# An attention kernel with a depthwise convolution: value products in three parts, uneven shares of the projection, and other tiles for evictions, swaps and rotations

## The diff under test

Each value product is cut into three parts (3, 3 and 2 of its 8 blocks of keys), issued at three consecutive tiles; the last group's stays whole. The projection's 108 matmuls, six at each of 18 tiles before, are given out by the table `SHARE` (0 to 9 per tile); the last step of an image keeps six per tile. An eviction of `pj` stands behind the exponent of the tile in which its group ends. The first swap goes from tile 8 to 5, the second from behind the 16th tile to tile 10; the second rotation's three VectorE pieces go from tiles 13, 14, 15 to 12, 13, 15, GpSimd's part and ScalarE's rounding move with them. VectorE's first two taps leave tile 0, GpSimd adds VectorE's sum of taps last instead of twelfth, and ScalarE copies the spread reciprocals out at other places in its list.

```diff
 DVE_TAPS = TAPS - POOL_TAPS
-DW_AT = POOL_TAPS - 2
+DW_AT = POOL_TAPS
 LAG = 2
...
 LATE = 7
+SLOTS = NQ + LAG + 1
 GROUPS = 32
...
 FREE = 1
+UNITS = 18
+VALUE_PARTS = ((0, 3), (3, 6), (6, NK))
+SHARE = (9, 9, 9, 9, 9, 9, 6, 6, 6, 9, 5, 4, 4, 6, 0, 0, 4, 4, 0)
+SHARE_LAST = (0,) * LATE + (6,) * 12
+GROUP_END = {sum(SHARE[:i + 1]) // UNITS - 1: i for i in range(SLOTS) if SHARE[i] and sum(SHARE[:i + 1]) % UNITS == 0}
+INVERSE_AT = {9: 0, 13: 1, 17: 2, 19: 3}
+GROUP_END_LAST = {a: LATE + 3 * a + 2 for a in range(4)}
...
             def step(t, b, j, jn, first, last):
-                late = LATE if last else 0
                 x_tile = lambda buf: buf[:].rearrange("p a n -> p (a n)")
...
                         sp.dma_start(w_sb[:, 2], w_scr[jn, :, 2]).then_inc(s_wv, 16)
-                    if i == 8 + late:
+                    if i == (14 if last else 5):
                         swap(t + 1, 0)
+                    if i == 10 and not last:
+                        swap(t + 1, 1)
+                        weights_kq(t + 1, j + 2)
                 if last:
...
                     residual(b, 1)
-                swap(t + 1, 1)
-                weights_kq(t + 1, j + 2)
+                    swap(t + 1, 1)
+                    weights_kq(t + 1, j + 2)
                 sp.wait_ge(s_s, t * NQ + NQ)
...
                     for n in range(2):
-                        if k == (10 if last else 5 + 6 * n) and not (last and n == 1):
+                        if k == (10 if last else 5 + 5 * n) and not (last and n == 1):
                             rotate_sin(t + 1, n)
...
-                late = LATE if last else 0
+                ends = GROUP_END_LAST if last else GROUP_END
                 own_biases(t + 1, jn)
                 for i in range(NQ + 5):
-                    for a in range(6):
-                        if i == 3 * a + 3 + late and not (last and a > 3):
-                            copy_out(t + 1, a)
-                    for n in range(2):
-                        if i == 9 + 6 * n + late and not (last and n == 1):
-                            rotated_high(t + 1, n)
+                    if i in INVERSE_AT:
+                        inverse_out(INVERSE_AT[i])
                     if LAG <= i < NQ + LAG:
                         turned_out(i - LAG)
-                    if i >= LAG + 5 and (i - LAG - 5) % NG == 0:
-                        inverse_out((i - LAG - 5) // NG)
                     if i < NQ:
...
                                              bias=neg_max[:, i:i + 1], accum_out=rowsum[:, i:i + 1]).then_inc(s_exp, 1)
+                    for a in ends:
+                        if i == ends[a]:
+                            copy_out(t + 1, a)
+                    for n in range(1 if last else 2):
+                        if i == (18 if last else 9 + 5 * n):
+                            rotated_high(t + 1, n)
                     if i == 2 and not first:
...
                 act.wait_ge(s_pev, t * 6 + 12)
+                act.wait_ge(s_mul, t * POOL_TAPS + POOL_TAPS)
                 pad(t)
...
-                def values(g):
-                    pe.wait_ge(s_ev, t * NQ + NG * (g + 1) + FREE)
-                    pe.wait_ge(s_att, t * NG + g + FREE)
-                    for k in range(NK):
+                def values(g, k_first, k_stop):
+                    if k_first == 0:
+                        pe.wait_ge(s_ev, t * NQ + NG * (g + 1) + FREE)
+                        pe.wait_ge(s_att, t * NG + g + FREE)
+                    for k in range(k_first, k_stop):
                         for h in range(2):
...
                                              p_turned[:, g % 2, h, k, :], start=(k == 0), stop=(k == NK - 1))
+                    if k_stop < NK:
+                        return
                     pe.wait_ge(s_rec, t * NG + (g + 1))
...
                 late = LATE if last else 0
-                for i in range(NQ + LAG + 1):
+                share = SHARE_LAST if last else SHARE
+                for i in range(SLOTS):
                     if i < NQ:
...
                         pe.wait_ge(g.xlo_ok, (b + 1) * NT + 2 * (i - late + 1))
-                    if i == 12 and not last:
+                    if i == 9 and not last:
                         pe.wait_ge(s_wv, t * 16 + 32)
-                    start = (i - late) * PER // 3
-                    here = late <= i < late + (12 if last else 18)
-                    if i >= LAG + 4 and (i - LAG - 4) % NG == 0:
-                        values((i - LAG - 4) // NG)
-                    if here:
-                        project(t + 1, start, start + PER // 3)
+                    if i == NQ + LAG:
+                        values(NG - 1, 0, NK)
+                    elif i >= LAG + NG and (i - LAG) % NG < 3:
+                        values((i - LAG - NG) // NG, *VALUE_PARTS[(i - LAG) % NG])
+                    project(t + 1, sum(share[:i]), sum(share[:i + 1]))
                 if last:
...
-                late = LATE if last else 0
                 nc.vector.tensor_copy(dw_cols[:], cols[:, j, :]).then_inc(s_cols, 1)
...
                         inverse((i - LAG - 3) // NG)
-                    if i >= LAG + 6 and (i - LAG - 6) % NG == 0:
-                        attended((i - LAG - 6) // NG)
                     if i < NQ:
...
                                                        op1=ALU.min, accum_out=neg_max[:, i:i + 1]).then_inc(s_min, 1)
+                    if i in INVERSE_AT:
+                        attended(INVERSE_AT[i])
                     if last and i == 3:
...
                             g.low(dve, b + 1, c)
-                        taps({0: 1, 2: 1, 3: 1, 4: 1, 8: 1, 9: 2, 10: 1, 11: 1, 12: 1, 13: 1}.get(i, 0))
+                        taps({2: 1, 3: 1, 4: 1, 9: 2, 10: 1, 11: 1, 12: 1, 13: 1, 14: 1, 15: 1}.get(i, 0))
                     else:
-                        taps({0: 2, 2: 1, 3: 1, 4: 1, 5: 1, 6: 1, 8: 1, 9: 1, 11: 1, 12: 1}.get(i, 0))
+                        taps({2: 1, 3: 1, 4: 1, 5: 1, 6: 1, 9: 1, 11: 1, 14: 1, 16: 2, 17: 1}.get(i, 0))
                         if i == 17:
...
                     for n in range(1 if last else 2):
-                        if i == 7 + 6 * n + late:
+                        if i == (16 if last else 7 + 5 * n):
                             rotate_cos(t + 1, n)
-                        if i == 8 + 6 * n + late:
+                        if i == (17 if last else 8 + 5 * n):
                             rotate_sum(t + 1, n)
-                        if i == 10 + 5 * n + late:
+                        if i == (19 if last else 10 + 5 * n):
                             rotated_low(t + 1, n)
...
                     output_low(t, j)
+                dve.wait_ge(s_dw, t * DVE_TAPS + DVE_TAPS)
                 value_out(t + 1)
```

## The program it belongs to

```
x: (8, 32, 32, 768); 12 heads of 64; mask: (12, 1024, 1024)
h = groupnorm(x)                                  # 32 groups
q = h @ wq.T + bq;  k = (h @ wk.T + bk) / 8;  v = h @ wv.T + bv
lepe = depthwise_conv_5x5(v) + lepe_b
qr, kr = (t * cos + rotate_every_two(t) * sin for t in (q, k))
attn = softmax(qr @ kr.T + mask)                  # per image and head, 1024 x 1024
out = x + (concat_heads(attn @ v) + lepe) @ wo.T + bo
```

## Where the time went without the edit

| | |
|---|---|
| median of three runs | 4463.99 us (4454.4 to 4476.3) |
| profiled execution: time, span | 4464.34 us, 4462.7 us |
| mean granted TensorE clock | 0.974 of full speed |
| busy: TensorE, VectorE, ScalarE, GpSimd | 88%, 66%, 66%, 50% of the span |
| chain that ended last | TensorE 49%, issue 18%, ScalarE 13%, GpSimd 9%, VectorE 7% |
| projection matmul waiting for an eviction of `kq`, of `v_sb` | 199.7 us, 42.9 us in all |
| transposes waiting for `p_turned` | 183.3 us in all |
| mean of one: turn-out (L599), exponent (L638), tap product (L613) on ScalarE | 1022, 1118, 1173 ns |

### Profiler output for the unedited kernel

How to read it: one execution, slowest core, us unless ns; L and a number is a source line. 1 busy time by engine, 2 the same in 40 slices (tenths; PEclk the granted TensorE clock), 3 DMA queues, 4 the chain that set the end, 5 groups by cost and what they waited for, 6 DMA issues and landing times.

```text
span 4462.7 us, 75141 instructions
## 1 busy us (share of the span) xinstructions
PE 3906.8 (88%) x24632; PEld 2305.1 (52%) x24632; DVE 2941.2 (66%) x3300; ACT 2941.6 (66%) x3947; POOL 2221.1 (50%) x972
## 2 busy tenths in 40 slices
PE   3988898888988989898898988888898888988888
PEld 1555545555455554555545555455554555455554
DVE  4767747677477764677656766577656776477673
ACT  3777747677477774677656766577656777577673
POOL 2555535555355563555534555355553555445553
PEclk9999999999999999999999999999999999999999
DMA  7545544545445444544454454544545455354453
GB/s 265 173 153 167 173 151 149 158 165 176 144 156 163 152 162 162 160 165 154 157 168 160 152 161 155 167 159 145 175 144 171 157 158 189 124 177 145 157 189 111
DMA packets 223008, 721.89 MB, mean 162 GB/s; under 512 B 31168, under 2 KB 31424, under 8 KB 218560
## 3 DMA queue, kind: packets, MB, share of 16 engines
q1 hardware_dynamic: 213952, 684.41, 46.7%
q0 software_dynamic: 8832, 34.61, 2.0%
HBM read 555.84 MB, written 34.60 MB: 132 GB/s over the span
## 4 chain that ended last, share of the span: by engine, by line
PE 49%; issue 18%; ACT 13%; POOL 9%; DVE 7%; DVEq 1%; ACTq 0%; DMA 0%; POOLq 0%; SPq 0%
PE pj L692 14%; PE pv L744 10%; PE ps L798 8%; PE pt L735 8%; PE ps L727 6%; POOL dw_all L533 6%; ACT prob L638 4%; DVE kq L826 4%; POOL kq_swap L505 3%; ACT tap L613 3%; ACT p_turned L599 3%; ACT kq L565 1%; DVE ps L902 1%; PE pv L750 1%; PE ps L704 1%
## 5 line engine op out<-in xcount | busy, mean ns | idle before, releaser
L533 POOL TENSOR_TENSOR dw_all<-dw_all,tap 128x1024 f32<-128x1024 f32 x576 | 1434.4, 2490 | 906.2 <-ACT tap L613 897.6
L692 PE MATMUL pj<-xraw,w_sb 128*128 128x512 f16 x5292 | 1321.1, 388 | 285.9 <-ACT kq L565 199.7
L902 DVE CUSTOM_DVE_ANT_0 ps<-ps,mask_sb 128x1024 f32<-128x1024 f32 x768 | 939.4, 1223 | 431.6 <-PE ps L727 407.8
L638 ACT ACTIVATE prob<-ps,neg_max 128x1024 f32<-128x1024 f32 x768 | 858.4, 1118 | 373.5 <-DVE neg_max L902 372.3
L599 ACT ACTIVATE p_turned<-pt 128x1024 f32<-128x1024 f32 x768 | 785.0, 1022 | 417.7 <-PE pt L735 417.6
L735 PE MATMUL pt<-ident,prob 128*128 128x128 f32 x6144 | 837.3, 281 | 185.7 <-ACT p_turned L599 183.3
L865 DVE SCALAR_TENSOR_TENSOR dw<-v_pad,dw_cols,dw 128x1024 f32<-128x1024 f32 x480 | 943.2, 1965 | 1.7
L735 PEld LDWEIGHTS pt<-ident,prob 128*128 128x128 f32 x6144 | 737.3, 146 | 389.1 <-issue 282.5
L692 PEld LDWEIGHTS pj<-xraw,w_sb 128*128 128x128 f16 x5292 | 498.9, 100 | 838.8 <-ACT kq L565 237.4
L613 ACT ACTIVATE tap<-v_pad,dw_cols 128x1024 f32<-128x1024 f32 x672 | 788.2, 1173 | 0.1
L744 PE MATMUL pv<-p_turned,v_nat 128*64 128x256 f32 x6144 | 711.1, 384 | 0.0
(11 more groups left out here) (70 smaller groups left out, 2593.5 us busy)
## 6 DMA issues: line engine op xcount, KB each, us to landing
mask_sb<-mask_in SPq DMA_DIRECT2D x768, 512.0 KB, 3.3
kq_swap<-kq SPq DMA_DIRECT2D x196, 256.0 KB, 3.9
w_sb<-w_scr SPq DMA_DIRECT2D x50, 768.0 KB, 6.4
xraw<-xt_in SPq DMA_DIRECT2D x18, 1536.0 KB, 8.4
k_hihi<-kq_hi SPq DMA_DIRECT2D x196, 128.0 KB, 2.4
k_lolo<-kq_lo SPq DMA_DIRECT2D x196, 128.0 KB, 2.4
x_res<-xt_in SPq DMA_DIRECT2D x96, 256.0 KB, 2.9
out_t<-out_sb POOLq DMA_DIRECT2D x96, 256.0 KB, 3.0
```

The costliest lines, as they stand in the source:

```text
L533: nc.gpsimd.tensor_tensor(dw_all[:], tap[:, 0] if k == 1 else dw_all[:], dw[:] if k == DW_AT else tap[:, n % 2], ALU.add).then_inc(s_add, 1)
L638: nc.scalar.activation(prob[:, i % NPROB, :], ps[:, i % 2].rearrange("p a n -> p (a n)"), ACT.Exp, scale=-1.0, bias=neg_max[:, i:i + 1], a ...
L692: mm = nc.tensor.matmul(pj[:], w_sb[:, n, k, s, :], xn[:, k, m, h * HALF:(h + 1) * HALF], start=(y == 0), stop=(y == PER - 1))
L902: nc.vector.tensor_tensor_reduce(out=ps[:, i % 2].rearrange("p a n -> p (a n)"), in0=ps[:, i % 2].rearrange("p a n -> p (a n)"), in1=mask_ ...
```

## On the chip

New time over old: 0.9284, so faster.

The changed kernel takes 4144.79 us in the median (4142.06 to 4146.35) against 4462.55 us of the kernel before, a ratio of 0.9284 with a 95% interval of 0.9261 to 0.9308: 317.8 us less, or 7.2 points (a point is one per cent of the time of the kernel before).

The account below looks back on a forecast made before the run. The prediction took TensorE's 67.9 us of issue per middle pair, plus some 4 us idle, as 72 us against 78.84; 6.8 us saved in 40 pairs, 272 us, gave 4,190 us, range 4,100 to 4,310.

Parts of the forecast that it names:

- A pair loses about 11 us to order, not to work: Middle pair before the change: it lasts 78.84 us, TensorE's issue adds up to 67.9, so about 11 us is lost.
- About 4 us stay idle, 72 us a pair after the change: Middle pair after: ScalarE near TensorE's load and VectorE's added 2 to 3 us keep some 4 us idle; 72 us.
- 6.8 us saved in each of 40 pairs, 272 us: Whole kernel: a pair falls from 78.84 to 72 us, 6.8 saved, in 40 pairs 272 us.
- Levelling the tiles, earlier evictions and the earlier swap each take a stop away: Middle pairs: level tiles, most eviction waits (199.7, 42.9 us) gone, no 5.27 us VectorE or 3.21 us TensorE stop.
- A few us fall away in each last step of an image, against added jitter: Eight last pairs: most normalization waits stay; the earlier swap saves a few us each, set against added jitter.
- The strongest way to the other side: VectorE, crowded in tiles 7 to 16, becomes the limit: Middle tiles: VectorE's queue delays score tiles, 16 us a pair against 11 winnable; about 4,660 us; chance of slower 0.04.

## Afterwards

### Why the prediction was right, and where its sum was off

**The main cause of the 317.8 us is the place of the second swap in the queue's list.** Before, the swapped lanes of the queries were sent off only behind the 16th mask load, which itself waits until VectorE has finished score tile 13. VectorE's list had the rotation that needs these lanes right behind that tile. So VectorE stood for the whole transfer, 5.27 us in a typical step (255.8 us in the run), no score tile got its mask meanwhile, and TensorE stood for 3.2 us a little later, when ScalarE's rounding waited for the rotation. With the swap moved to tile 13 in the kernel before, and only a load of weights moved along, which nothing in the loop waited for, the kernel took 0.9512 of the time before; the whole change takes 0.9284. So this move alone gives 4.9 of the 7.2 points, two thirds (in the profiled executions 4.6 of 8.0 us a step). In the changed kernel with the swap and its rotation put back the time was 1.0159 of the kernel before: the rest of the change without the early swap makes the kernel slower.

**The other third needs several parts at once.** Beside the moved swap, value products in three parts gave 0.9466, evictions behind the exponent 0.9483, and the table of shares 1.0089. In the changed kernel, making the value products whole again gave 0.9287 and putting the evictions back 0.9225 (72.30 us a step against 72.32), no loss to speak of, but both together gave 0.9517. So in these runs the last 2.3 points came only with the table, the early swaps and the early rotations *and* one of the two, parts or early evictions; the second of them is spare. With the evictions alone moved in the kernel before, the waits for evictions of keys and queries fell from 199.7 to 48.8 us, while those for turn-outs rose from 183.3 to 271.5 us. What is not shown is how this third divides between the table, the earlier swaps and rotations, and the moved taps: these stayed together in every run that reached it. Parts and early evictions together without the table, the earlier rotations without the table, and the moved taps by themselves were not tried.

Step by step:

- *A pair loses about 11 us to order, not to work.* Right, and somewhat low. TensorE's issue adds up to 67.9 us; a step took 80.31 us and now takes 72.32. The prediction did not name the clock: of the 8.0 us that were won, about 1.7 are stretches at a lower granted clock, which no step of the changed kernel's loop has (the steps before that had none took 78.63 us).
- *About 4 us stay idle, 72 us a pair after the change.* The number is right: 72.32 us, in all 32 steps of the loop. The reason is half right. Of the 4.4 us above 67.9, some 2.0 are waits (1.70 + 0.33) behind VectorE's slow rotation and ScalarE's list, as was said. About 2 more are what the changes between value products and other matmuls cost, which cutting the products makes more frequent and which the prediction put at nothing. That the sum came out at 72 is in part luck.
- *6.8 us saved in each of 40 pairs, 272 us.* Mis-sized: 8.0 us in the 32 steps of the loop and 7.6 in the 8 first steps, 316 us. The term that failed is the length before. The prediction's stretch began 0.16 us behind the step's first score matmul and ended at 2133.99, 1.35 us ahead of the next step's at 2135.34, and so it read 78.84 us where the pair took 80.35; the mean of the steps was 80.31 us. That is 1.47 us too little in 40 steps, 59 us; the 0.32 us by which 72 was too low for the pair after gives 13 us back. Together they are the 45 us between the 4,190 us that were forecast and the 4,145 that were measured.
- *Levelling the tiles, earlier evictions and the earlier swap each take a stop away.* Right that the stops went (waits for evictions from 242.6 to 16.4 us, for swapped lanes from 255.8 to 19.0 us), but the prediction gave the three one price together, and they are worth very different amounts: the swap 4.9 points by itself, the early evictions 1.7 by themselves and nothing more once the rest is there, the table less than nothing beside a swap at tile 13 with the old rotations.
- *A few us fall away in each last step of an image, against added jitter.* Little of either came: 91.6 to 90.8 us, and the steps of the loop now agree within 0.02 us.
- *The strongest way to the other side: VectorE, crowded in tiles 7 to 16, becomes the limit.* VectorE did slow down, from 57.8 to 62.8 us busy in a step, since more of its work runs beside GpSimd. In the whole run its taps took 137 us more (1965 to 2250 ns each) and the two operations of the rotation 94 us more; the median of the rotation's add went from 1226 to 2845 ns. The Trainium skill, "SBUF — State Buffer", section "SBUF: two separate sides", says that the port pair shared by VectorE and GpSimd is an exclusive lock which the later engine waits for; the trace agrees, with 1224 ns for the shortest of these adds, beside an idle GpSimd, and 3308 ns for the longest, beside a busy one. But a step has room for it: with 63 of 72 us busy, VectorE held TensorE up only in the 1.70 us near the step's end, to which the chain leads through VectorE's list and the mask loads. The danger was real in another form: with the swap at tile 13, the new table and the old rotations, a step took 81.9 us.

### What to carry to other kernels

Where one engine's list waits for a transfer, look first at where the transfer stands in the issuing queue's list, and at what the instruction ahead of it there waits for: here the swap stood behind a mask load that waited for the very engine that wanted the swap, and moving it gave two thirds of the gain. A wait total says who came last, not what its removal is worth: early evictions alone took away 150.9 us of waits on keys and queries and made the kernel only 1.7% faster, since 88 us came back as waits for the next thing in ScalarE's list. A part of a change can be worth less than nothing by itself: the table, which takes work out of the last tiles, brought the kernel from 0.9512 to 1.0089 of the time before while the old rotations still stopped TensorE there, and it is in the best kernels here, at 0.92 to 0.93.

### What the runs showed of the hardware

- A wait of TensorE can cost more than its length. The 3.21 us behind the second rotation were followed, in one pair, by 6 us at a granted clock of 0.72 in the mean, partly at 1.2 and partly at 2.4 GHz, and that pair took 1.7 us more. Another pair with the same wait kept 1.00. The Trainium skill, "TensorE: Matmul & The Clock Gate", Part 1, says that the array falls back to 1.2 GHz when it has been idle; the first pair agrees, the other shows no fall.
- Going from turns to a value product (tiles of 128x64 among tiles of 128x128) and back costs about 0.15 and 0.11 us of issue. Three parts take 1.45 + 1.45 + 1.01 = 3.91 us where one whole product takes 3.60, so two more beginnings cost 0.31; six projection matmuls behind a value product take 1.40 us instead of 1.29. The number format is not the reason: six projection matmuls (fp16) right behind a turn (fp32, 128x128) took 1.29 us. The chain of the changed kernel:

```profile
1937.75 1.01 PE pv L757 x8
...
1939.20 1.40 PE pj L704 x6
...
1946.02 1.45 PE pv L757 x12
```

  The Trainium skill, "TensorEngine Tiling (Array Packing)", section "Key Properties", says that a change of the tiling mode drains TensorE; these rows agree with a drain of 0.1 to 0.15 us.
